# Position tables ahead of an attention, halves of columns and passes of GpSimd in another, masked keys on GpSimd in a third

### Which function is being tuned?

```python
x = x + _L0_xattn_ref(_layernorm(x), ctx, ...)   # windows of 16 keys
x = x + _L0_ffn_ref(_layernorm(x), ...)
x = x + _L1_xattn_ref(_layernorm(x), ctx, ctx)
x = x + _L1_ffn_ref(_layernorm(x), ...)          # tables are now made at its end
x = x + _L2_xattn_ref(_layernorm(x), ctx, ctx, pos, mask, ...)
x = x + _L2_ffn_ref(_layernorm(x), ...)
x = x + _L3_xattn_ref(_layernorm(x), ctx, ctx, ...)
x = x + _L3_ffn_ref(_layernorm(x), ...)

# L0 attention: B 4, C 64, T 512, 8 heads
dots = jnp.einsum('bhdt,bhdtw->bhtw', qh, k_win) * scale
attn = jax.nn.softmax(dots, axis=-1)
out = jnp.einsum('bhtw,bhdtw->bhdt', attn, v_win)

# L2 attention: 32 query heads, 8 key heads, D 128, 512 positions
cos = cos_t[position_ids][:, None]
sin = sin_t[position_ids][:, None]
q = q * cos + _rotate_half(q) * sin
k = k * cos + _rotate_half(k) * sin
scores = jnp.where(mask == 0, -1e9, q @ k.T / sqrt(D))

# L3 attention: 16 heads of 8 x 4 states
scores = jnp.einsum('bhqdm,bhkdm->bhqkm', qh, kh) / math.sqrt(dk)
weights = jax.nn.softmax(scores, axis=3)
out = jnp.einsum('bhqkm,bhkdm->bhqdm', weights, vh)
```

### Which lines change?

In the first attention the order of the 64 steps is by halves of 256 columns: a step takes four tiles of 256 columns instead of two of 512, with eight matmuls instead of four. VectorE divides and splits two cuts of the weights ahead of the steps; GpSimd does the other two between its sums of pairs. Twelve filler matmuls fall away, and the moments of the next norm are taken by halves.

At the end of the second network the positions, the mask, the one-hot matrix and the product with the tables are made; the filler matmuls ahead of the third attention are gone. The memory of the third attention is laid out anew, its loads start earlier, its transposes use other banks, the first half of the first group's keys is made between the transposes and the second half after the queries.

In the fourth attention ScalarE copies the keys raw, and GpSimd writes them four times under masks.

```diff
         for c, cut in enumerate(cuts):
             pe.wait_ge(*exp_done(c + 1))
             for w in range(WIN):
-                s = mm(pe, bank[:, c, 0:P], m.const("ident"), dots[:, w, cut], w, WIN)
+                s = mm(pe, bank[:, SUM_BANK[c], 0:P], m.const("ident"), dots[:, w, cut], w, WIN)
             s.then_inc(sum_mm.sem, 1)
-        stay_busy(m, pe, 7, 22)
+        stay_busy(m, pe, 4, 10)
         pe.wait_ge(*selt_done(1))
-        pe.wait_ge(*low_done(4))
+        pe.wait_ge(*sum_done(2))
+        pe.wait_ge(*low_v(2))
...
         for n in range(4 * WIN):
-            p, w = n // WIN, n % WIN
+            half, q, w = n // (2 * WIN), n // WIN % 2, n % WIN
             if n >= 2:
                 pe.wait_ge(*av_done(n - 1))
-            for x, part in enumerate((hi, lo)):
-                for i, t in enumerate(PAIRS[p]):
-                    rows = slice(t // 2 * 32, t // 2 * 32 + 32)
-                    s = pe.matmul(bank[:, n % 2 * 2 + i, :], lhsT=seltr[rows, t * P:(t + 1) * P], rhs=part[rows, w, :],
-                                  start=x == 0, stop=x == 1)
+            if n == 2 * WIN:
+                pe.wait_ge(*low_g(2))
+            for i in range(2):
+                for x, part in enumerate((hi, lo)):
+                    for j in range(2):
+                        t = 4 * q + 2 * j + i
+                        rows = slice(t // 2 * 32, t // 2 * 32 + 32)
+                        s = pe.matmul(bank[:, n % 2 * 2 + j, i * CUT:(i + 1) * CUT], lhsT=seltr[rows, t * P:(t + 1) * P],
+                                      rhs=part[rows, w, half * CUT:(half + 1) * CUT], start=x == 0, stop=x == 1)
             s.then_inc(wide_mm.sem, 1)
             if n % 2 and n >= 5:
                 to_out((n - 5) // 2)
...
-        def divide(c):
+        def inverse(c):
             v.wait_ge(*sum_mm(c + 1))
-            v.reciprocal(f(SUM, D)[:, cuts[c]], bank[:, c, 0:P]).then_inc(sum_done.sem, 1)
+            v.reciprocal(f(SUM, D)[:, cuts[c]], bank[:, SUM_BANK[c], 0:P]).then_inc(sum_done.sem, 1)
+
+        for c in range(2):
+            inverse(c)
             v.wait_ge(*sum_done(c + 1))
-            v.tensor_tensor(dots[:, :, cuts[c]], dots[:, :, cuts[c]], over_w(SUM, cuts[c]), ALU.mult).then_inc(att_done.sem, 1)
-
-        def low(c):
+            v.tensor_tensor(dots[:, :, cuts[c]], dots[:, :, cuts[c]], over_w(SUM, cuts[c]), ALU.mult).then_inc(att_v.sem, 1)
+        for c in range(2):
             v.wait_ge(*hi_done(c + 1))
             v.tensor_tensor(lo[:, :, cuts[c]], dots[:, :, cuts[c]], hi[:, :, cuts[c]].bitcast(F32),
-                            ALU.subtract).then_inc(low_done.sem, 1)
-
-        divide(0)
-        for c in range(1, 4):
-            divide(c)
-            low(c - 1)
-        low(3)
+                            ALU.subtract).then_inc(low_v.sem, 1)
+        inverse(2)
+        inverse(3)
...
         def add(p):
+            half, q = p // 2, p % 2
             v.wait_ge(*out_mm(8 * (p + 1)))
-            for i, t in enumerate(PAIRS[p]):
-                x = f(X + t * D, D)
-                v.scalar_tensor_tensor(x, bank[:, 4 + p % 2 * 2 + i, :], bias0[:, 3:4], x, ALU.add,
-                                       ALU.add).then_inc(add_done.sem, 1)
-            for i, t in enumerate(PAIRS[p]):
-                v.wait_ge(*add_done(2 * p + i + 1))
-                m.moments(v, 1, t)
+            for i in range(2):
+                x = f(X + (4 * q + 2 * i) * D, 2 * D, 2, D)[:, :, half * CUT:(half + 1) * CUT]
+                v.scalar_tensor_tensor(x, bank[:, 4 + p % 2 * 2 + i, :].rearrange("p (t n) -> p t n", t=2),
+                                       bias0[:, 3:4], x, ALU.add, ALU.add).then_inc(add_done.sem, 1)
+            for i in range(4):
+                t = 4 * q + i
+                v.wait_ge(*add_done(2 * p + i // 2 + 1))
+                ins = v.bn_stats(f(MOM + 12 * t + 6 * half, 6), f(X + t * D + half * CUT, CUT))
+                if half:
+                    m.own(v, ins)
+                    ins = v.bn_aggr(f(MEAN + 2 * t, 2), f(MOM + 12 * t, 12))
+            if half:
+                m.own(v, ins)
+                v.tensor_scalar(f(RSTD + 4 * q, 4), f(MEAN + 8 * q, 8, 4, 2)[:, :, 1], EPS, None,
+                                ALU.add).then_inc(m.var_done.sem, 1)
...
+        def divide(c):
+            g.wait_ge(*sum_done(c + 1))
+            g.tensor_tensor(dots[:, :, cuts[c]], dots[:, :, cuts[c]], over_w(SUM, cuts[c]), ALU.mult).then_inc(att_g.sem, 1)
+
+        def low(c):
+            g.wait_ge(*hi_done(c + 1))
+            g.tensor_tensor(lo[:, :, cuts[c]], dots[:, :, cuts[c]], hi[:, :, cuts[c]].bitcast(F32),
+                            ALU.subtract).then_inc(low_g.sem, 1)
+
         for k in range(2 * WIN):
-            at = AV + 2 * k % SLOTS * 2 * D
+            a, b = f(SLOTS[2 * k % 8], 1024), f(SLOTS[2 * k % 8 + 1], 1024)
             g.wait_ge(*av_done(2 * k + 2))
-            g.tensor_tensor(f(at, 2 * D), f(at, 2 * D), f(at + 2 * D, 2 * D), ALU.add).then_inc(pair_done.sem, 1)
-            if k == 27:
+            g.tensor_tensor(a, a, b, ALU.add).then_inc(pair_done.sem, 1)
+            if k == 1:
+                divide(2)
+            if k == 5:
+                divide(3)
+            if k == 8:
+                low(2)
+            if k == 12:
+                low(3)
+            if k == 28:
                 m.rsqrt_half(g, 1, 0)
...
+        sp.wait_ge(*up_mm(2 * NU1))
+        sp.dma_start(pos.bitcast(I32), dram["pos"]).then_inc(pos_in.sem, 16)
+        m.load(sp, ROPE, dram["rope"], rope_in)
+        sp.dma_start(keep.bitcast(I32), dram["mask"]).then_inc(mask_in.sem, 16)
...
+        pe.wait_ge(*lat_out(NT))
+        pe.wait_ge(*rope_lo(1))
+        for c in range(MAXPOS // P):
+            pe.wait_ge(*pos_set(c + 1))
+            for j in range(2):
+                for h in range(2):
+                    for x in range(2):
+                        s = pe.matmul(bank[:, 4 + 2 * j + h, :], lhsT=ropes[x][:, c * 2 * D2 + j * D2:][:, 0:D2],
+                                      rhs=hot[:, c * N + h * HALF:c * N + (h + 1) * HALF], start=c + x == 0,
+                                      stop=(c == MAXPOS // P - 1 and x == 1))
+                    if c == MAXPOS // P - 1:
+                        s.then_inc(rope_mm.sem, 1)
...
+        def positions():
+
+            v.wait_ge(*pos_in(16))
+            m.own(v, v.tensor_copy(pos, pos.bitcast(I32)))
+            m.own(v, v.tensor_scalar(wrap, pos, 0.0, float(MAXPOS), ALU.is_lt, ALU.mult))
+            m.own(v, v.tensor_tensor(pos, pos, wrap, ALU.add))
+            m.own(v, v.tensor_scalar(pos, pos, 0.0, float(MAXPOS - 1), ALU.max, ALU.min))
+            v.wait_ge(*rope_hi(1))
+            v.tensor_tensor(ropes[1][:, :], f(ROPE, 1024), ropes[0][:, :].bitcast(F32), ALU.subtract).then_inc(rope_lo.sem, 1)
+            v.wait_ge(*mask_in(16))
+            m.own(v, v.tensor_scalar(fill, keep.bitcast(I32), 0.0, None, ALU.is_equal))
+            m.own(v, v.tensor_scalar(keep, fill, -1.0, 1.0, ALU.mult, ALU.add))
+            m.own(v, v.tensor_scalar(fill, fill, NEG / D2 ** -0.5, None, ALU.mult))
+            v.wait_ge(*lat_mm(NT))
+            for c in range(MAXPOS // P):
+                v.tensor_scalar(hot[:, c * N:(c + 1) * N], pos, m.const("posid")[:, c:c + 1], None,
+                                ALU.is_equal).then_inc(pos_set.sem, 1)
...
+                if t == 5:
+                    act.wait_ge(*rope_in(16))
+                    act.activation(ropes[0][:, :], f(ROPE, 1024), ACT.Copy).then_inc(rope_hi.sem, 1)
...
-        sp.wait_ge(*start)
-        sp.dma_start(f(POS, N).bitcast(I32), dram["pos"]).then_inc(pos_in.sem, 16)
+        sp.wait_ge(*latents_made)
+        group_load(sp, 0, 0, 2048, STG_Q, q_in)
+        group_load(sp, 0, 3072, 5120, STG_O, o_in)
+        sp.wait_ge(*downs_made)
         group_load(sp, 0, 2048, 3072, STG_KV, kv_in)
-        group_load(sp, 0, 0, 2048, STG_Q, q_in)
-        m.load(sp, STG_ROPE, dram["rope"], rope_in)
-        sp.dma_start(f(MK, N).bitcast(I32), dram["mask"]).then_inc(mask_in.sem, 16)
-        group_load(sp, 0, 3072, 5120, STG_O, o_in)
         sp.wait_ge(*wq_lo0(1))
...
-        pe.wait_ge(*m.rows_read)
-        stay_busy(m, pe, 7, 16)
-        pe.wait_ge(*start)
-        for t in range(NT):
+        def turn_rows(t):
             pe.wait_ge(*m.xn_done(24 + t + 1))
             if t >= 4:
                 pe.wait_ge(*xlo(t - 3))
-            turn4(m, pe, t % 4, f(C + t * D, D)).then_inc(m.turned.sem, 1)
-        pe.wait_ge(*xlo(NT))
...
+        for t in range(4):
+            turn_rows(t)
+        pe.wait_ge(*start)
         pe.wait_ge(*kv_in(16))
         k_rows(0, 0)
+        for t in range(4, NT):
+            turn_rows(t)
+        pe.wait_ge(*xlo(4))
+        pe.wait_ge(*wq_lo0(1))
+        for q in range(QH2):
+            q_rows(0, q, 0)
         k_rows(0, 1)
-        pe.wait_ge(*wq_lo0(1))
-        q_rows(0, 0, 0)
-        q_rows(0, 1, 0)
-        positions()
```

(75 more changed lines are left out.)

90 lines of the change are left out of this document (29 added, 61 removed).

### What did one profiled run look like?

The page is one execution under the profiler, slowest core; times in us unless marked ns, Lnnn a source line. Parts: engine busy times, 40 slices in busy tenths (PEclk is TensorE's granted clock), DMA queues, the critical chain, the costliest instruction groups (busy, mean ns, idle before and its releaser), DMA issues.

```text
span 1755.0 us, 22284 instructions
## 1 busy us (share of the span) xinstructions
PE 1629.3 (93%) x9412; PEld 1174.9 (67%) x9412; DVE 1002.7 (57%) x1328; ACT 482.9 (28%) x700; POOL 548.2 (31%) x378
## 2 busy tenths in 40 slices
PE   8989989998889989999999999998899988879998
PEld 2264348886458867787787887877655466558886
DVE  5987863225543474564555645555551388676665
ACT  4130020001531234233432333323112377530000
POOL 3916642220543314131431314312040222441121
PEclk9989989999999998999999999999999999989999
DMA  3000031101100031011010110100301021500000
GB/s 122 1 1 0 1 145 51 46 0 76 51 13 0 1 120 48 16 58 37 25 48 25 49 37 24 37 1 1 146 0 24 1 51 27 185 1 13 9 11 18
DMA packets 18018, 66.54 MB, mean 38 GB/s; under 512 B 1440, under 2 KB 9760, under 8 KB 13312
## 3 DMA queue, kind: packets, MB, share of 16 engines
q1 hardware_dynamic: 17920, 65.12, 10.7%
HBM read 58.82 MB, written 2.10 MB: 35 GB/s over the span
## 4 chain that ended last, share of the span: by engine, by line
PE 76%; DVE 13%; ACT 5%; issue 3%; POOL 2%; DMA 1%; SPq 0%; ACTq 0%; DVEq 0%; POOLq 0%
PE banks L270 45%; PE banks L264 26%; PE banks L399 2%; DVE arena L442 2%; PE banks L1873 1%; ACT dense L1987 1%; DVE arena L234 1%; DVE arena L1411 1%; POOL w_lo L2331 1%; PE banks L2127 1%; DVE grouped_split L1443 1%; PE banks L1275 1%; ACT arena L1512 1%; ACT arena L1511 1%; ACT dense L2001 1%
## 5 line engine op out<-in xcount | busy, mean ns | idle before, releaser
L270 PE MATMUL banks<-grouped_split 128*128 128x512 f32 x1536 | 372.3, 398 | 13.2 <-DVE grouped_split L1443 6.1
L270 PEld LDWEIGHTS banks<-grouped_split 128*128 128x128 f32 x1536 | 287.3, 191 | 77.3 <-DVE grouped_split L1443 9.3
L1578 POOL TENSOR_TENSOR arena<-arena,grouped 128x512 f32<-128x512 f32 x80 | 103.3, 1297 | 337.3 <-ACT arena L1512 337.2
L270 PE MATMUL banks<-experts_split 128*128 128x512 f32 (+1 forms) x792 | 181.6, 392 | 1.9 <-DVE experts_split L627 1.9
L270 PEld LDWEIGHTS banks<-experts_split 128*128 128x128 f32 (+1 forms) x792 | 146.5, 185 | 36.3 <-issue 2.5
L1398 DVE TENSOR_TENSOR arena<-banks,grouped 128x512 f32<-128x512 f32 x80 | 54.7, 684 | 145.9 <-ACT arena L1512 145.9
L264 PE MATMUL banks<-arena 128*128 128x64 f32 (+2 forms) x730 | 120.4, 318 | 13.1 <-DMA arena<-in_c 6.4
L264 PEld LDWEIGHTS banks<-arena 128*128 128x128 f32 x730 | 104.5, 199 | 36.0 <-issue 25.9
L655 DVE SCALAR_TENSOR_TENSOR arena<-banks,experts,arena 128x512 f32<-128x512 f32 x64 | 47.8, 751 | 111.3 <-PE banks L270 111.2
L1411 DVE TENSOR_TENSOR arena<-arena 128x512 f32<-128x512 f32 x80 | 70.6, 882 | 54.3 <-POOL arena L1578 54.2
L509 POOL TENSOR_TENSOR window<-window 128x1024 f32<-128x1024 f32 x32 | 75.7, 2370 | 70.7 <-DVE window L483 70.6
(11 more groups left out here) (286 smaller groups left out, 2984.6 us busy)
## 6 DMA issues: line engine op xcount, KB each, us to landing
grouped<-in_attn SPq DMA_DIRECT2D x16, 1024.0 KB, 5.0
experts<-in_expert SPq DMA_DIRECT2D x8, 1024.0 KB, 4.8
linear<-in_ffn SPq DMA_DIRECT2D x1, 4096.0 KB, 14.7
grouped<-in_attn SPq DMA_DIRECT2D x8, 512.0 KB, 3.5
dense<-arena SPq DMA_DIRECT2D x16, 256.0 KB, 4.5
dense<-in_w SPq DMA_DIRECT2D x1, 3584.0 KB, 12.1
dense<-in_attn SPq DMA_DIRECT2D x1, 3072.0 KB, 12.6
dense<-in_w SPq DMA_DIRECT2D x1, 2688.0 KB, 9.2
```

The costliest lines, as they stand in the source:

```text
L270: s = pe.matmul(dst, lhsT=lhsT[i], rhs=rhs[j], start=(k == 0 and x == 0), stop=(k == n - 1 and x == 2))
L1578: g_.tensor_tensor(rot, rot, f(SIN + h * HALF, HALF), ALU.mult).then_inc(rot_sin.sem, 1)
```

### How long did it take before?

| what | before |
|---|---|
| median of 3 runs (lowest to highest) | 1749.71 us (1748.24 to 1754.53) |
| the profiled execution: its own time, its span | 1756.28 us, 1755.0 us |
| TensorE matmul, busy | 1629.3 us (93%) |
| VectorE, busy | 1002.7 us (57%) |
| ScalarE, busy | 482.9 us (28%) |
| GpSimd, busy | 548.2 us (31%) |
| mean granted clock of TensorE | 0.967 |
| the chain that ended last | TensorE 76%, VectorE 13%, ScalarE 5%, issue 3%, GpSimd 2% |

### What was expected?

The prediction took TensorE to bound the kernel in all three changed places. Its terms summed as 1749.7 - 19 (loop start) - 5 (clock) + 2 (first attention) - 5 (fourth attention) = 1723 us, range 1708 to 1739.

### Faster or slower?

Change in run time: -1.4%.

The changed kernel takes 1726.49 us (median of 4 runs, 1721.83 to 1729.75); the kernel before took 1751.71 us beside it (median of 4 runs, 1748.24 to 1754.53). The ratio is 0.9855, with a 95% interval of 0.9829 to 0.9882: 25.2 us less, between 20.7 and 30.0 us.

A forecast was written before the change was run, and what follows sets the result against it.

The forecast's parts named there:

- the loop over groups 19 us earlier: Third attention's start: with tables moved and TensorE's work reordered, the loop starts at 645.5 instead of 664.92 us, 19 us.
- the clock at the loop's start: Third attention, loop over groups: without the 4.32 us wait in front the clock should hold, 5 us more gained.
- a start 8 us earlier that GpSimd's four passes eat: First attention: TensorE starts at 112.7 instead of 120.1 us, but GpSimd's passes of 4.7 us each eat the gain.
- the prediction's first sentence: Whole change: TensorE bounds the kernel in all three places where the change acts.
- twice as many weight loads and a longer last add cost 2 us: First attention: doubled weight loads and a longer last add make the kernel 2 us longer.
- For the fourth attention it had 5 us: Fourth attention: keys no longer hold ScalarE for 2.79 us; six times 0.9 us, 5 us in all.
- GpSimd's four copies were put at 7.3 us: Fourth attention: GpSimd's four operations take 7.3 us at 0.91 us for 256 columns, with about 9 us available.
- The way to a slower kernel: First, fourth and third attention: doubled loads 19 us, late keys 12 us, low clock; about 1757 us, slower 0.02.

### Why was the prediction right?

The kernel became 25.2 us faster (20.7 to 30.0 us); the prediction had 27 us. It got the main mechanism right, and it came so close in the sum because several errors cancel, as told below.

**The main cause is the start of the third attention.** With the tables and the new order there alone the kernel took 1725.4 us against 1754.22, and from the norm in front to the norm behind, the third attention took 602.0 us; in the four profiled kernels that keep the old one it took 625.0 to 625.3. The gain arises at its start. From the norm's first scaling to the values of the first group it is 37.8 instead of 64.7 us, 26.9 us less, in three parts:

- The table product leaves the path: 7.5 us. It went into the second network, where VectorE had 12.40 us idle and TensorE ran fillers. With the tables there and everything else in the old order, the loop over groups starts 35.2 instead of 42.7 us behind the norm (the kernel gains 9.6 us). VectorE's new order made a wait there 2.2 us longer, so the tables' own share is rather more, and that of the next item less.
- The order fills waits with work: 12.2 us beyond that. The first keys stand between the transposes, and queries begin when half of the input is split; the loop starts 23.0 us behind the norm. 3.0 of these 12.2 us are slow keys (10.14 for 7.13 us) behind a wait of 3.87 us that TensorE's old order makes once the tables are moved; in the kernel before, that wait was 1.67 us and the keys took 7.13 us.
- The clock holds from the loop's start on: 7.2 us. Behind the old order's wait for the last rotation (4.32 us before) the granted clock was 0.50 for 12 us, the lower of TensorE's two levels, 1.2 GHz: three matmuls took 1.65 us for 0.94. With the tables moved, the old order, and fillers in its two waits, nothing else changed, these matmuls ran at full speed: 7.4 us less from the loop's start to the values, and the kernel took 1736.9 us against 1750.4 (without the fillers, 1744.6 against 1754.2). The Trainium skill says in "TensorE: Matmul & The Clock Gate", section "What's actually happening", that "the default state is throttled, and activity releases the throttle". By that rule the trace agrees: the waits that carry fillers cost no clock.

**Step by step.** The prediction put the loop over groups 19 us earlier. Measured from the norm, it starts 19.65 us earlier. That was right, by adding up the pieces that TensorE must do (3.6 us of keys, 2.7 us for a query) in their new order, and looking which operand of VectorE each needs.

It gave the clock at the loop's start 5 us. The mechanism was right and the size 7.2 us, since not only the matmuls and scores of the loop's first pieces were slow but also the 36 matmuls behind them (10 us instead of 8.3).

It missed that 3.7 us come back inside the loop: 0.9 us in the first group, 0.1 us between, and 2.7 us in the last group, where 32 scores and 48 matmuls take 18.0 instead of 14.7 us at the low clock. This is no accident of one execution: in all four profiled kernels with the tables moved, in the new order or the old, the 32 scores take 5.3 to 7.1 us, and in all four without, 3.76 us. Why the clock falls at another wait there is not settled; no run was made for it.

For the first attention it had 2 us more: a start 8 us earlier that GpSimd's four passes eat, and 2 us for the weight loads and a longer last add. The first half was right. GpSimd set the pace of the first fourteen sums, which ended at 169.95 us (168.24 before; the prediction had 167.5), so TensorE did not bound this stretch, though the prediction's first sentence has it so; with the four passes left out the fourteenth ended 9.5 us sooner, and the stage 4.1 us sooner. The step "twice as many weight loads and a longer last add cost 2 us" failed: sixteen matmuls of 256 columns take 1.22 us and eight of 512 took 1.20, so the loads cost nothing, and from the last output matmuls to the norm it is 5.7 instead of 5.2 us. That the whole change's trace has 2.0 us more in this stage is luck: the same code alone has 0.3 us less there, and made no difference to the kernel (ratio 0.9992, 0.9974 to 1.0011).

For the fourth attention it had 5 us: the stage is 5.7 us shorter, for the reason given: the longer of two units went from 8.09 to 7.15 us when ScalarE no longer held the exponentials for 2.79 us. The part alone gave a ratio of 0.9979 (0.9958 to 1.0). GpSimd's four copies were put at 7.3 us, from masked copies of 256 columns that take 0.91 us each; they take 3.01 us, since copies of 512 columns take 0.75 us each. In the code the costly ones of 256 columns gather pieces of eight columns at a stride; that this is the reason was not tested. The Trainium skill says in "GPSIMD Engine Reference", section "4.1 Engine selection", that GpSimd is about twice as slow as VectorE with two inputs and "roughly line-rate" with one; by the trace that is 0.75 us for 512 columns with one tensor, where a product of two tensors takes 1.29. The masked copies of 256 columns, with one tensor too, don't fit that. GpSimd was idle for 11.73 us there before the change, so the error did no harm.

The sum of the traces, 26.9 - 3.7 - 2.0 + 5.7 = 26.9 us, agrees with the measured total. That it also agrees with the 27 us of the prediction is partly luck: three terms were 0.7, 2.2 and 0.7 us too small, and a loss of 3.7 us had no term at all. The profiled executions differ by 30.0 us; the other 3 us lie mainly in the second network, which took 384.9 us before and 381.3 us after. Three other profiled kernels with the old second network took 379.3 to 381.3 us for it, so this is no gain of the change. The part with the third attention alone came out at 28.8 us by its medians, as much as the whole; the parts' intervals are 6 to 9 us wide, and what parts and whole differ by stays open.

The way to a slower kernel that the prediction named (loads that cost 0.6 us a pair, keys 2 us late, a low clock at the start of the groups) came true in none of its three terms: pairs of steps still follow each other every 3.06 us (3.05 before), the units with keys take 7.15 us, and the granted clock is 1.00 at the loop's start.

### What carries over to other kernels?

At a border between stages, list for each piece of TensorE's work the operand that it waits for, and put pieces that need little (products with unsplit input, tables that depend on no activation) into the waits: here, with the tables moved and the rest in the old order, two waits of 3 to 4 us cost themselves and 10.4 us more in slow matmuls behind them. Then look further on: in this kernel the clock fell at another wait, in the last group, and took 2.7 us back. Where no work is at hand, fillers get back the clock's part. Work moved from VectorE to GpSimd only gains if GpSimd has the time for it in that very stretch: passes of 4.5 us against 0.66 us to spare in each pair gave nothing, where copies of 3 us in an idle stretch of 11.73 us gave the 5.7 us that were hoped for.

### What did the runs show of the hardware?

The same code takes several microseconds more or less, and the granted clock differs with it. Up to the norm of the third attention the kernel with only the fourth attention changed is the kernel before, and yet it gets there at 613.28 instead of 622.26 us. Busy times and granted clock (the column behind POOL) of before in two of these stretches, from the view of windows:

```profile
237.00:430.00 193.00, 188.52 (x832) 152.81 (x832) 71.58 (x134) 21.18 (x20) 39.14 (x10) 0.97 0.15 55
430.00:622.00 192.00, 173.20 (x744) 125.61 (x744) 89.14 (x165) 58.91 (x101) 75.59 (x57) 0.96 0.08 32
```

The same of the kernel with the fourth attention changed:

```profile
237.00:430.00 193.00, 183.96 (x821) 148.97 (x819) 73.17 (x135) 23.72 (x28) 38.89 (x10) 1.00 0.15 58
430.00:622.00 192.00, 175.50 (x777) 128.80 (x778) 90.46 (x171) 61.01 (x102) 75.87 (x57) 0.98 0.10 40
```

0.97 and 0.96 against 1.00 and 0.98. From 237.37 us (233.70 with the fourth attention changed) to the norm, 5.3 of the 9.0 us arise. This fits the scatter of the kernel before, 1746.64 to 1759.04 us in 19 runs, and it is why parts of 2 to 5 us can be read in a trace, from marks close by, but hardly in a total. It isn't the same everywhere: the second network, with the same code, took 379.3 to 384.9 us in four profiled kernels, the third attention 625.0 to 625.3 us.

Matmuls with weights of 32 rows that go to different rows of the array in turn hide their loads: sixteen loads of 32 x 128 beside sixteen matmuls of 256 columns fit into 1.22 us, and eight loads beside eight matmuls of 512 columns, as many columns in all, took 1.20 us.
